# Pairwise products of 32 feature vectors: two loads instead of three, and six early stores from ScalarE's queue

## The edit

SP issues two loads: `W` with features 0 to 11 of the first tile (rows of 3,328 bytes), then the other 52 features of both tiles, as rows of 13,312 bytes; the host lays `x` out by partition for this. The triangle of the first tile is cut otherwise: for each of its first six rows, the pairs that need only features 0 to 11 (11, 10, 9, 8, 7 and 6 pairs, 51 in all) come first, as six chunks whose stores ScalarE's queue issues; then the other 20 pairs of each of these rows, as six chunks on SP, then the rest, on SP. ScalarE issues its six stores ahead of its copies of step 4, and waits for the chunks there. The first tile's second group of eight features is transposed and projected in two steps of four. The second tile is cut as before. The amount of data is the same; there are two loads and 32 stores, for three and 29.

```diff
-FIRST_STEPS = (2, 2, 4)
-FIRST_LOAD = 8
-PAIR_CUTS = ((7, 18, 31, 46, 61, 75), ())
-FEATURE_CUTS = ((3, 4, 5, 6, 8, 11, 15, 20), ())
+FIRST_STEPS = (2, 2, 4, 4, 4)
+FIRST_LOAD = 12
+CORNER = 6
+FEATURE_CUTS = (7, 8, 11, 15, 20)
...
+def store_ranges(t, F):
+
+    begins = row_begins(F)
+    if t == 0:
+        inner = [(begins[i], begins[i] + FIRST_LOAD - 1 - i) for i in range(CORNER)]
+        outer = [(begins[i] + FIRST_LOAD - 1 - i, begins[i + 1]) for i in range(CORNER)]
+        whole = [begins[i] for i in (CORNER, *FEATURE_CUTS, F - 1)]
+        return inner + outer + list(zip(whole, whole[1:]))
+    ends = [0, *(sum(TAPER[:n]) for n in range(1, len(TAPER))), begins[-1]]
+    return list(zip(ends, ends[1:]))
...
     def load_of(t, f):
-        return next(n for n, (start, end) in enumerate(loads[t]) if start <= f < end)
+        return 0 if t == 0 and f < FIRST_LOAD else 1
...
         @block.sync
         def _(sp):
-            sp.dma_start(W_x_sb[:, 0:1 + FIRST_LOAD, :], W_x).then_inc(x_landed[0][0], 16)
+            sp.dma_start(W_x_sb[:, 0:1 + FIRST_LOAD, :], W_x).then_inc(x_landed[0], 16)
+            sp.dma_start(W_x_sb[:, 1 + FIRST_LOAD:, :], x_rows[:, FIRST_LOAD:, :]).then_inc(x_landed[1], 16)
+
             for t in range(TILES):
-                for n, (start, end) in enumerate(loads[t]):
-                    if (t, n) == (0, 0):
-                        continue
-                    sp.dma_start(x_sb[t][:, start:end, :], x_tiles[t, :, start:end, :]).then_inc(x_landed[t][n], 16)
-
-            for t in range(TILES):
-                for c in range(len(chunks[t])):
+                for c in range(CORNER if t == 0 else 0, len(chunks[t])):
...
+            def store_corner():
+                for c in range(CORNER):
+                    act.wait_ge(chunk_ready, c + 1)
+                    q = slice(*ranges[0][c])
+                    act.dma_start(out_tiles[0, :, q, :], products[:, q, :]).then_inc(stored[0][c], 16)
+
             copy_xT(0)
             copy_xT(1)
             for s in range(1, len(steps)):
+                if s == 3:
+                    store_corner()
                 if s + 1 < len(steps):
                     copy_xT(s + 1)
                 copy_xw(s)
...
-                    while t > 0 and gone < len(chunks[t - 1]) and cuts[t - 1][gone] < cuts[t][c + 1]:
-
-                        dve.wait_ge(stored[t - 1][gone], 16)
-                        gone += 1
+                    for u, (first, end) in enumerate(ranges[t - 1] if t > 0 else []):
+                        if covered <= first < ranges[t][c][1]:
+
+                            dve.wait_ge(stored[t - 1][u], 16)
+                    covered = ranges[t][c][1]
```

More of the change, by code:

```diff
@@ L33, with row_begins @@
 ALIGN = 256
[L36 to L55, removed]
+def row_begins(F):
+    return [i * (2 * F - 1 - i) // 2 for i in range(F)]
@@ new lines, in store_ranges, with pair_pieces @@
+def store_ranges(t, F):
[7 more added lines that the diff above has]
+    return list(zip(ends, ends[1:]))
+def pair_pieces(F, ranges):
+    begins = row_begins(F)
+    chunks = []
+    for first, end in ranges:
+        pieces = []
+        for i in range(F - 1):
+            a, b = max(first, begins[i]), min(end, begins[i + 1])
+            if a < b:
+                pieces.append((i, i + 1 + a - begins[i], b - a, a))
+        chunks.append(pieces)
@@ L56, in pair_pieces @@
     return chunks
 def pairwise_interaction_kernel(nc: bass.Bass, x: bass.AP, W_x: bass.AP, out: bass.AP):
-    B, F, E = x.shape
+    TILES, F, E = x.shape[1], x.shape[2], x.shape[3]
     PAIRS = F * (F - 1) // 2
-    TILES = B // LANES
     TWOS = GROUP // 2
-    assert B % LANES == 0 and 2 * E == LANES and F % GROUP == 0 and TWOS * LANES == 512
-    x_tiles = x.rearrange("(t p) f e -> t p f e", p=LANES)
+    assert x.shape[0] == LANES and 2 * E == LANES and F % GROUP == 0 and TWOS * LANES == 512
@@ L72, in pairwise_interaction_kernel @@
+    x_rows = x.rearrange("p t f e -> p (t f) e")
     out_tiles = out.rearrange("(t p) q e -> t p q e", p=LANES)
-    cuts = [store_cuts(t, F) for t in range(TILES)]
-    chunks = [pair_pieces(F, cuts[t]) for t in range(TILES)]
+    ranges = [store_ranges(t, F) for t in range(TILES)]
+    chunks = [pair_pieces(F, ranges[t]) for t in range(TILES)]
     chunks_before = [sum(len(chunks[u]) for u in range(t)) for t in range(TILES)]
-    loads = [[(0, FIRST_LOAD), (FIRST_LOAD, F)] if t == 0 else [(0, F)] for t in range(TILES)]
@@ L80, in pairwise_interaction_kernel @@
     steps = [(0, sum(FIRST_STEPS[:s]), n) for s, n in enumerate(FIRST_STEPS)]
-    steps += [(t, f, GROUP) for t in range(TILES) for f in range(0, F, GROUP)][1:]
-    assert sum(FIRST_STEPS) == GROUP and FIRST_STEPS[0] == 2
+    steps += [(t, f, GROUP) for t in range(TILES) for f in range(0, F, GROUP)][sum(FIRST_STEPS) // GROUP:]
+    assert sum(FIRST_STEPS) % GROUP == 0 and FIRST_STEPS[0] == 2
     def step_of(t, f):
@@ L105, in pairwise_interaction_kernel @@
         products = sb("products", [LANES, PAIRS, E])
-        W_x_sb = sb("W_x_sb", [LANES, 1 + F, E])
+        W_x_sb = sb("W_x_sb", [LANES, 1 + TILES * F, E])
         W_sb = W_x_sb[:, 0, :]
-        x_sb = [W_x_sb[:, 1:, :]] + [sb(f"x_sb{t}", [LANES, F, E])[:] for t in range(1, TILES)]
+        x_sb = [W_x_sb[:, 1 + t * F:1 + (t + 1) * F, :] for t in range(TILES)]
         xw_sb = [sb(f"xw_sb{t}", [LANES, F, E]) for t in range(TILES)]
@@ L121, in pairwise_interaction_kernel @@
         identity_ready = sem("identity_ready")
-        x_landed = [[sem(f"x_landed{t}_{n}") for n in range(len(loads[t]))] for t in range(TILES)]
+        x_landed = [sem("first_features_landed"), sem("other_features_landed")]
         transposed = sem("transposed")
@@ L155, in _ @@
                         sp.wait_ge(stored[t][c - IN_FLIGHT], 16)
-                    q = slice(cuts[t][c], cuts[t][c + 1])
+                    q = slice(*ranges[t][c])
                     sp.dma_start(out_tiles[t, :, q, :], products[:, q, :]).then_inc(stored[t][c], 16)
@@ L168, in transpose @@
                 for load in range(load_of(t, f0), load_of(t, f0 + n - 1) + 1):
-                    pe.wait_ge(x_landed[t][load], 16)
+                    pe.wait_ge(x_landed[load], 16)
                 if s >= 2:
@@ L230, in _ @@
         def _(dve):
+            landed = 0
             for t in range(TILES):
-                landed = 0
                 xw_steps = 0
-                gone = 0
+                covered = 0
                 for c in range(len(chunks[t])):
-                    while t > 0 and gone < len(chunks[t - 1]) and cuts[t - 1][gone] < cuts[t][c + 1]:
-                        dve.wait_ge(stored[t - 1][gone], 16)
-                        gone += 1
+                    for u, (first, end) in enumerate(ranges[t - 1] if t > 0 else []):
+                        if covered <= first < ranges[t][c][1]:
+                            dve.wait_ge(stored[t - 1][u], 16)
+                    covered = ranges[t][c][1]
                     for i, j, n, place in chunks[t][c]:
                         while landed <= load_of(t, j + n - 1):
-                            dve.wait_ge(x_landed[t][landed], 16)
+                            dve.wait_ge(x_landed[landed], 16)
                             landed += 1
@@ L262, in build_program @@
 def build_program(nc, rows, F, E):
-    x = nc.dram_tensor("x", (rows, F, E), F32, kind="ExternalInput").ap()
+    x = nc.dram_tensor("x", (LANES, rows // LANES, F, E), F32, kind="ExternalInput").ap()
     W_x = nc.dram_tensor("W_x", (LANES, 1 + FIRST_LOAD, E), F32, kind="ExternalInput").ap()
@@ L282 @@
     for c in range(CORES):
-        own = np.ascontiguousarray(x[c * rows:(c + 1) * rows])
-        inputs.append({"x": own, "W_x": np.concatenate([W2, own[:LANES, :FIRST_LOAD]], axis=1)})
+        own = x[c * rows:(c + 1) * rows].reshape(rows // LANES, LANES, F, E)
+        inputs.append({"x": np.ascontiguousarray(own.transpose(1, 0, 2, 3)),
+                       "W_x": np.concatenate([W2, own[0, :, :FIRST_LOAD]], axis=1)})
     r = run_bass_kernel_spmd(nc, inputs, core_ids=list(range(CORES)))
```

## The program it belongs to

```python
i_idx, j_idx = jnp.triu_indices(32, k=1)      # 496 pairs i < j
xw = jnp.einsum('bfe,ed->bfd', x, W)
return xw[:, i_idx, :] * x[:, j_idx, :]       # 2048 x 496 x 64
```

## The kernel as it stood

| | before |
|---|---|
| median of 3 runs | 104.52 us (104.17 to 104.94) |
| profiled execution, its own time | 104.36 us |
| its span on the slowest core | 102.6 us (all cores: 101.7 to 102.6) |
| DVE busy | 71.6 us, 70% of the span, in one stretch from 6.1 to 78 us |
| PE busy / ACT busy | 24.1 / 11.6 us, both over by 30 us |
| moved by DMA | 34.66 MB, of it 2.13 MB read; mean 338 GB/s |
| granted TensorE clock | 1.00 on all cores |

### One profiled run, no edit

How to read it: one execution, slowest core, us unless ns; L and a number is a source line. 1 busy time by engine, 2 the same in 40 slices (tenths; PEclk the granted TensorE clock), 3 DMA queues, 4 the chain that set the end, 5 groups by cost and what they waited for, 6 DMA issues and landing times.

```text
span 102.6 us, 535 instructions; the slowest of 8 cores (101.7 to 102.6 us)
## 1 busy us (share of the span) xinstructions
PE 24.1 (23%) x160; PEld 20.0 (20%) x160; DVE 71.6 (70%) x77; ACT 11.6 (11%) x29; POOL 0.7 (1%) x6
## 2 busy tenths in 40 slices
PE   0199999999920000000000000000000000000000
PEld 0077888888910000000000000000000000000000
DVE  0049999999999999999999999999994000000000
ACT  5034334443320000000000000000000000000000
POOL 2000000000000000000000000000000000000000
DMA  2999999999999999999999999999998999888994
GB/s 53 317 260 365 418 371 357 329 346 369 369 353 356 371 347 347 334 360 360 357 349 346 353 358 342 355 345 360 346 356 329 351 327 367 330 333 343 350 379 161
DMA packets 4610, 34.66 MB, mean 338 GB/s; under 512 B 512, under 2 KB 640, under 8 KB 2944
## 3 DMA queue, kind: packets, MB, share of 16 engines
q1 hardware_dynamic: 4608, 34.64, 95.0%
HBM read 2.13 MB, written 32.51 MB: 338 GB/s over the span
## 4 chain that ended last, share of the span: by engine, by line
DVE 67%; DMA 6%; issue 2%; DVEq 0%; SPq 0%
DVE products L256 67%; DMA W_x_sb<-x 6%; SPq L142 0%; DVEq L90 0%; DVEq L253 0%; DVEq L243 0%; DVEq L238 0%
## 5 line engine op out<-in xcount | busy, mean ns | idle before, releaser
L256 DVE TENSOR_TENSOR products<-xw_sb,x_sb 128x192 f32<-128x192 f32 (+23 forms) x42 | 36.0, 939 | 0.0
L256 DVE TENSOR_TENSOR products<-xw_sb,W_x_sb 128x896 f32<-128x896 f32 (+27 forms) x30 | 31.1, 1118 | 0.0
L189 PE MATMUL xw_ps<-W_x_sb,xT_sb 64*128 64x64 f32 x124 | 15.4, 425 | 0.0
L189 PEld LDWEIGHTS xw_ps<-W_x_sb,xT_sb 64*128 64x128 f32 x124 | 13.9, 324 | 2.7 <-issue 2.3
L256 DVE TENSOR_TENSOR products<-xw_first,W_x_sb 128x960 f32<-128x960 f32 (+3 forms) x5 | 4.6, 965 | 6.6 <-PE xw_first L189 6.1
L219 ACT COPY xw_sb<-xw_ps 128x256 f32<-128x256 f32 (+2 forms) x18 | 5.3, 346 | 9.6 <-PE xw_ps L189 9.6
L212 ACT COPY xT_sb<-xT_ps 128x512 f32<-128x512 f32 (+2 forms) x10 | 5.0, 501 | 7.6 <-PE xT_ps L175 7.6
L175 PE MATMUL xT_ps<-identity,W_x_sb 128*128 128x128 f32 x16 | 4.7, 433 | 4.5 <-DMA W_x_sb<-W_x 4.5
L175 PE MATMUL xT_ps<-identity,x_sb 128*128 128x128 f32 x16 | 4.5, 431 | 0.0
L175 PEld LDWEIGHTS xT_ps<-identity,W_x_sb 128*128 128x128 f32 x16 | 2.8, 213 | 4.9 <-issue 4.4
L175 PEld LDWEIGHTS xT_ps<-identity,x_sb 128*128 128x128 f32 x16 | 2.9, 216 | 0.5
## 6 DMA issues: line engine op xcount, KB each, us to landing
out<-products SPq DMA_DIRECT2D x2, 2112.0 KB, 12.9
out<-products SPq DMA_DIRECT2D x5, 768.0 KB, 4.3
out<-products SPq DMA_DIRECT2D x1, 2368.0 KB, 12.4
out<-products SPq DMA_DIRECT2D x1, 2240.0 KB, 14.3
out<-products SPq DMA_DIRECT2D x1, 1984.0 KB, 16.8
out<-products SPq DMA_DIRECT2D x1, 1792.0 KB, 18.0
out<-products SPq DMA_DIRECT2D x2, 832.0 KB, 6.3
out<-products SPq DMA_DIRECT2D x1, 1600.0 KB, 9.4
```

The source lines that it names most:

```text
L189: done = nc.tensor.matmul(to, xT_sb[s % 2][rows, m, :], W_sb[rows, :], start=True, stop=True)
L256: last = nc.vector.tensor_tensor(products[:, place:place + n, :], one.to_broadcast([LANES, n, E]), x_sb[t][:, j:j + n, :], ALU.mult)
```

## Measured

Run time went up by 1.1%.

The changed kernel is slower: 105.73 us, median of 4 runs (105.60 to 106.34), beside 104.73 us (104.17 to 104.95) for the kernel before. The ratio is 1.0107, 95% interval 1.0066 to 1.0148. That is 1.12 us (1.07% of 104.73), and 105.73 us lies above the forecast range of 103.3 to 105.2 us. The profiled execution took 106.34 us; its span is 104.6 us on the slowest core, core 6 (all cores: 102.4 to 104.6).

A forecast was written before the change was run, and what follows sets the result against it. The prediction took the DMA engines to bound the kernel almost from end to end. From 104.52 us it took off 0.3 us for a better read rate at the start, giving 104.2 us, range 103.3 to 105.2.

The forecast's parts named there:

- the larger first load: Start: first load grows by 0.13 MB, 0.4 us, so VectorE starts near 6.5 us for 6.07; VectorE runs ahead of stores.
- the DMA bounds the kernel: Almost end to end: the one queue is busy for 95% of the span, 0.97 or more from 3 us on.
- only the start is in play: Bytes stay the same, so only gaps or a poor rate at the start can be won, 0.84 us at most counted.
- The big load: Second load at the start: all loads' 2.13 MB in by about 9.2 us alone, between 9.5 and 11 us when sharing.
- the corner stores would keep the engines fed: After the loads: 1.67 MB of corner stores feed the engines to about 13.4 us, with hardly a gap before the next chunk.
- a hole of 1 us in the DMA: After the corner stores, if the big load lands after 12 us: 105.6 us; slower by over 1% had chance 0.13.
- the 51 corner pairs: VectorE's first chunks: 3.7 us, to 10.2 us, scaled from 3.95 us for 54 pairs.
- longer rows and fewer loads would read faster: Loads at the start: longer rows, one load fewer and stores not queuing behind loads may win 0.3 us.
- The three additional stores: Store stream: three more stores cost next to nothing under a full queue.

## Looking back

### Why the prediction was wrong

**The measured outcome and its main cause.** The kernel became 1.07% slower (1.0066 to 1.0148), 1.12 us. The DMA engines set the time, and their bytes stayed at 34.66 MB. What changed is that less was moved in the first 15 us: 4.01 MB instead of 4.41 MB for each core, which at the later rate of 353 GB/s are 1.15 us. The main cause is two delays of about the same size, one behind the other. First the loads were read more slowly: by 8 us, when no store had landed, a core was 0.55 us behind as a mean. The new layout of the input and the larger first load slow the reads, as each was shown to do alone. Then ScalarE issued the first store late, at 9.38 us instead of 6.30 us (means of the cores), which by 15 us had cost the other 0.60 us: with the stores back on SyncE's queue nothing was added after 8 us (0.69 us behind at 8 us and 0.68 at 15). On the slowest core the DMA stood still from 10.5 to 11 us. Either delay alone costs most of the loss. With only the first six stores of the kernel before moved to the same place in ScalarE's program, the time rose by 1.14% (1.0061 to 1.0166); with the changed kernel's stores put back on SyncE's queue and all else kept, it was still 0.79% above before (1.0051 to 1.0106).

**Right: the DMA bounds the kernel, and only the start is in play.** From 20 to 75 us both kernels moved 353 to 354 GB/s, and the lag of 1.15 us was there by 15 us. The big load also landed about where it was forecast, between 9.5 and 11 us: at 10.8 us as a mean, 10.3 to 11.4 us over the cores. The Trainium skill, "HBM Reference", section "Specifications (TRN2)", gives an effective share of about 358 GB/s for each core when both cores of a pair use their memory; the traces agree to within 2%, with 352 to 354 GB/s as a mean of the cores in that stretch in every kernel here.

**Wrong, the step that failed: that the corner stores would keep the engines fed.** The prediction took each chunk to be stored when VectorE had it ready, and so put the wait for ScalarE at nothing, without a reason. It reckoned when chunks are ready and when loads end, and never asked where ScalarE stands in its own program then. ScalarE had to copy out the projection of features 4 to 7 (step 2) before its first store. So on every core the store left 4.69 to 4.70 us after the first load had landed, while in the kernel before, on SyncE, it left 2.25 us after it. The prediction did name a hole of 1 us in the DMA as the way to slower, but between the corner stores and the next chunk, caused by a late big load. The hole came earlier, between the loads and the first store. With two of the six stores issued 1.08 us earlier from the same queue, the ratio was 1.0074 (1.0052 to 1.0095), and with all six back on SyncE's queue 1.0079 (1.0051 to 1.0106). That points to the moment and not the queue, but both intervals overlap with that of the whole change, so the proof of this cause is the kernel before with its stores moved. There the first store left 3.38 us later, for 3.08 us in the changed kernel, so that its 1.14% is somewhat more than the changed kernel's delay would cost alone. That neither run in the changed kernel comes down to 1 is due to the next point. VectorE's share of the step was off as well: the 51 corner pairs, forecast at 3.7 us, took 4.5 us on the slowest core (7.26 to 11.78 us), of it 0.41 us of waiting for a copy of ScalarE's.

**Wrong: that longer rows and fewer loads would read faster.** The prediction hoped for 0.3 us from rows of 13,312 bytes, one load fewer, and stores that need not queue behind the loads. Reading got slower instead. Splitting the big load in two again changed nothing in the time that shows (1.0103, 1.0073 to 1.0133). With the stores on SyncE it raised the rate from 5 to 10 us from 256 to 296 GB/s, in one profiled execution each, and left the time within the interval (1.0079 and 1.0067), so a small cost of the single load stays open. What is shown to slow the reads is the layout that the long rows needed: rows of a tile 16,384 bytes apart in DRAM instead of 8,192. Put alone into the kernel before, it cost 0.57% (1.0025 to 1.0088), and the rate from 5 to 10 us fell from 312 to 280 GB/s. By 8 us all six kernels measured with this layout were 0.46 to 0.69 us behind, and the three others with the old one at most 0.31 us. The prediction had no term for it at all. Why this spacing reads more slowly no run here shows. The Trainium skill, "DMA: Bandwidth & Descriptors", section "Latency and other measured facts", tells of lower rates, in copies within HBM, at row pitches of large powers of two from 512 KiB to 8 MiB, and advises to pad the pitch or to lay tiles out contiguously. Contiguous tiles were the faster ones here too; but the pitch is 16 KiB and these are loads, so the runs cannot say that it is the same effect.

**Mis-sized: the larger first load.** The first load was forecast to land 0.4 us later; it landed 0.63 us later as a mean of the cores (4.68 for 4.05 us), and 0.31 us later with the larger load alone. Its price was set at nothing, since VectorE runs ahead of the stores. VectorE does, but the first store hangs on the first landing. Twelve features instead of eight in the first load of the kernel before cost 0.35% (1.0009 to 1.0060).

**The parts don't add up, and this is in the mechanism.** Alone they cost 1.14, 0.57 and 0.35%, together 1.07%. Reading and waiting for the first store run side by side. On every core of every kernel here the first store landed after the last load, even where it was issued 4 us ahead of it, which suggests that stores fill the DMA only once the loads are nearly through. That would make the later of the two delays the one that is seen. With the six stores late and the reads fast, the DMA had little to do from 9 to 10.5 us (135, 30 and 80 GB/s in the three half microseconds, mean of the cores); in the changed kernel the slow reads still filled part of that time. Once the stores leave at 7.2 us, the slow reads remain. This fits that undoing the late stores gave back only 0.28%, and undoing the layout, with the load split and the stores on SyncE, 0.29%; the intervals of these differences are wide. With the stores on SyncE, the load split and the old layout, 0.38% remained (1.0015 to 1.0061). It is the size of the larger first load alone, but that this is all of it was not tried; the smaller chunks and the two extra steps are in that remainder too.

**Not at fault: the smaller packets and the second queue as such.** The three additional stores bring smaller packets, but from 12 to 15 us, when they are on their way, the slowest core moved 416 GB/s for 389 before (413 for 398 as a mean of the cores). The Trainium skill, "DMA: Bandwidth & Descriptors", section "Issuing engines are not separate DMA queues", says that DMAs started by ScalarE and by SyncE run on the same 16 engines, and that starting them from several engines saves only time of the issuing sequencer. These runs agree: no gain of the second queue shows, and SyncE, which had nothing else to do, was the better issuer by 2.17 us (2.52 for 4.69 us after the landing).

### What to carry to other kernels

A store put on a compute engine's queue leaves when that engine's program reaches it, not when its data is ready; in a DMA-bound kernel with loads at the start, lay the issue time of the first store against the time when the loads run out. A longer row in DRAM is no gain by itself if the layout behind it spreads the rows: try the layout alone first. Where two delays overlap, undoing either in the changed kernel shows little of it, while putting each alone into the old kernel shows its whole price; neither number is the share that it had in the change. What separated them here was to count the bytes moved by a moment at which only one of the two could have acted.

### What the runs showed of the hardware that was not expected

- With the same three loads, in rows of the same lengths, the DMA moved 280 instead of 312 GB/s from 5 to 10 us, most of it reads, when the rows of a tile lay 16,384 instead of 8,192 bytes apart, on eight cores at once.
- With a load still in the queue the engines were partly idle: 209 GB/s at a busy share of 0.52 from 6 to 9 us on the slowest core of the kernel with the corner stores on SyncE. What they waited for, no trace here shows.
- Just after the start of the stores the rate is above the steady one for some microseconds: on the slowest core 402 and 389 GB/s from 9 to 12 and 12 to 15 us before, and 416 from 12 to 15 us after, for 352 and 353 later. That did not make up for a low rate while reading: at 20 us the lag of the changed kernel was still 1.06 us, (6.145 - 5.770) MB over 353 GB/s.
